# A fused decoder layer: the token pipeline without its loop, and three biases moved from TensorE rows to VectorE additions

## The chip, the cores and the metric

The kernel runs on one core of one Trainium2 chip. The metric is device time in microseconds (us) for one execution; less is better. Engine names in the profile: PE is TensorE (matmuls), PEld its weight loads, DVE VectorE, ACT ScalarE, POOL GpSimd, SP SyncE (it issues most DMAs here).

## The reference, cut to what matters

The input is 64 sequences of 64 tokens of width 256, so 4096 tokens. One decoder layer is computed in float32:

```python
h  = layernorm(x);  x = x + attention(h)            # linear attention, 16 heads of 16, products of two projections
h  = layernorm(x);  x = x + cross_attention(h, ctx) # q = h@Wq+bq, k = ctx@Wk+bk, v = ctx@Wv+bv, output @Wo+bo
y  = layernorm(x);  h = rmsnorm(y);  x = x + y + shared_ffn(h) + routed_ffn(h)     # 32 experts, top 4
```

The biases `bq`, `bk`, `bv` and `bo` are inputs of 256 numbers each, and are added to the projections of the cross attention. As the kernel does it, that attention is computed for each token over its own 16 heads (for every token a 16 by 16 table of scores), which is why many 32 by 32 matmuls appear.

## The kernel before, in words

There are 32 tiles of 128 tokens. A software pipeline works on eight of them at once: at step n each engine does stage A0 for tile n, A1 for tile n-1, A2 for n-2, B for n-3, T1 for n-4, T2 for n-5, C1 for n-6 and C2 for n-7. There are 39 steps (`STEPS = NT + C2`). Each engine has its own function `step(st)` whose parts `if st.on(...)` stand in the order in which that engine runs them; engines wait for each other by counting semaphores (`st.wait("kv_ps", B)` waits until tile n-3 has reached that point). Nothing reorders the work: what stands behind a waiting instruction on its engine waits too.

The helper `pipeline` (L336) writes steps 0 to 9 out, then makes a loop on each engine whose body holds two steps and which runs 11 times (steps 10 to 31), then writes steps 32 to 38 out. Within the loop the wait values come from registers, outside they are constants.

Of the stages, these matter here:

- PE, L543: the query and key products of stage A1, 16 matmuls of 128x128, the first work of a PE step. Each fp32 matmul of the program is two records (x32 for 16).
- PE, L530: `project`, two accumulating matmuls: `v_ps` (TA), `Wo_ps` (S), `wo_ps` (S), `kv_ps` (TA, 512 columns: key and value of the cross attention), `Q_ps` (S, 256 columns).
- PE, L526: `bias`, a matmul of the identity with the bias replicated on all 128 partitions (`b_x`), which opens the accumulation in the PSUM bank, for `Wo_ps`, `kv_ps` and `Q_ps`.
- PE, L588, L605 and L619: one after another 64 matmuls of 32x32 (T2), 16 of 32x64 (A1) and 64 of 32x32 (T1). Each has its own weight load.
- PE, L521: `flip`, two transposes by the identity: of att, x1n (needs ACT's L767), hrow and xn.
- PE, L660: gate and up products of the shared FFN, for which ACT must first have copied hT (L754).
- ACT: at the start of a step it copies key and value from PSUM bank TA into `k_p` and `v_p` (L782 and, by the helper `copy`, L754); then comes the layernorm of stage B up to x1n (L787 to L767). Near the end of a step it copies the query from S into `q_p` (L754), then runs the softmax's exponential (L844, waits for `scm_ok`) and the copy of hT.
- DVE: its step starts with the transposes of pr, q_p and k_p (L960, L970, L977) with the statistics of stage B (L965, L974) between them, and ends with the maximum and the subtraction of the softmax (L1110, L1113) and the top-4 search (L1119 on, waits for `eg_ok` of ACT).

After the pipeline come a planning stage, 160 blocks of 128 rows through the experts (L706 to L734, its own loops) and the final sum over four experts (L1223, L1227). None of these is touched.

Of the kernel before, what the change touches and what calls it, by code (L numbers as in the profile page):

```python
# [24 lines left out]
ALU = mybir.AluOpType  # L25
# [5 lines left out]
D = 256  # L31
H = 16
DK = D // H
# [12 lines left out]
def decoder_layer_kernel(nc, a, out):  # L46
# [24 lines left out]
    with ExitStack() as ctx:  # L71
# [72 lines left out]
        v_p = prod[:, 2, :].rearrange("p (b h i) -> p b h i", b=2, h=H)  # L144
        q_t = prod[:, 3, 0:512].rearrange("p (c h t) -> p c h t", h=H, t=2)
# [190 lines left out]
        def pipeline(eng, step):  # L336
            for n in range(HEAD):
                step(Step(eng, n // 2, n % 2))
            with eng.Fori(HEAD // 2, NT // 2) as half:
                for q in range(2):  # L340
                    step(Step(eng, half, q))
            for n in range(NT, STEPS):
                step(Step(eng, n // 2, n % 2))
# [14 lines left out]
        def token_tiles(eng, step):  # L358

            for q in range(4):  # L360
                step(Step(eng, 0, q, 4))
            with eng.Fori(1, NT // 4) as turn:
                for q in range(4):
                    step(Step(eng, turn, q, 4))

# [134 lines left out]
        def _(pe):  # L500
# [23 lines left out]
            def bias(bank, b):  # L524

                mm(bank, ident[:], b, start=True, stop=False)  # L526

# [5 lines left out]
            def step(st):  # L533
# [26 lines left out]
                if st.on(C1):  # L560
                    st.wait("s_ok", A2)
                    bias(S[:, 2, 0:D], b_x[:, 3, :])
                    st.wait("attT_ok", C1)
                    project(S[:, 2, 0:D], attT, W_o, "Wo_ps", biased=True)
# [57 lines left out]
                if st.on(A2):  # L622
                    st.wait("kv_cp", B)
                    st.wait("v_ok", A1)
                    bias(TA[:], b_x[:, 1:3, :].rearrange("p n d -> p (n d)"))
                    pe.wait_ge(c_in[st.par(A2)], st.dma(A2))
                    project(TA[:], c_t[:, st.par(A2)], lent[:, 2048:3072].rearrange("p (k d) -> p k d", k=KC), "kv_ps", biased=True)
# [6 lines left out]
                if st.on(B):  # L634
                    st.wait("attT_ok", C1)
                    st.wait("s_ok", A1)
                    bias(S[:, 1, 0:D], b_x[:, 0, :])
                    st.wait("x1T_ok", B)
                    project(S[:, 1, 0:D], x1T, W_q, "Q_ps", biased=True)
# [102 lines left out]
        def _(act):  # L742
# [29 lines left out]
            def kv_heads(bank):  # L772
                return bank.rearrange("p (h d) -> p h d", h=H)

            def step(st):
# [3 lines left out]
                if st.on(B):  # L779
                    st.wait("kv_ps", B)  # L780
                    st.wait("kt_ok", B + 2)
                    nc.scalar.copy(k_p[:, st.par(B), :, 0:DK], kv_heads(TA[:, 0:D]))  # L782
                    st.wait("vt_ok", B + 2)
                    copy(v_p[:, st.par(B), :, 0:DK], kv_heads(TA[:, D:2 * D]), "kv_cp")
# [52 lines left out]
                if st.on(B):  # L837
                    st.wait("Q_ps", B)
                    st.wait("qt_ok", B + 2)
                    copy(q_p[:, st.par(B), :, 0:DK], kv_heads(S[:, 1, 0:D]), "Q_cp")  # L840
# [61 lines left out]
        def _(v):  # L902
# [52 lines left out]
            def step(st):  # L955
                if st.on(T2):

                    st.wait("pr_ok", T2)
                    st.wait("av_ps", T2 + 1)
                    nc.vector.transpose(pr_t[:].rearrange("p c i -> p (c i)"), pr.rearrange("p c i -> p (c i)")  # L960
                                        ).then_inc(s["prt_ok"], 1)
# [144 lines left out]
                if st.on(T1):  # L1106
# [7 lines left out]
                       ).then_inc(s["scm_ok"], 1)  # L1114
                if st.on(C1):
# [288 lines left out]
```

## Time and profile before

| | |
|---|---|
| median of 3 runs | 1192.61 us (1189.1 to 1193.74) |
| the profiled execution | 1186.32 us |
| its span, first to last instruction | 1184.6 us |
| mean granted TensorE clock | 0.897 of full speed |
| busy: PE, PEld, DVE, ACT, POOL | 947.7, 758.2, 653.6, 522.4, 437.0 us |

The pipeline takes the span from about 23 to 758 us, the experts from about 785 to 1110 us, the final sum the rest. The share of busy time is a mean over these stages. The 40 slices of the page are 29.6 us each; a digit is the busy share in tenths, and PEclk the clock that TensorE was granted:

```
PE   2668898889999999999999866368888898888400
PEclk9778988989999999999999887669999989999755
DMA  7995143311111111111111213123344434444498
```

Slices 9 to 21 are the loop over steps 10 to 31.

### The profile page before, as it was taken

To read this page: it belongs to the slowest core of one execution; us is meant where nothing else is said; L and a number is where in the kernel's file an instruction comes from. 1 tells how busy PE (TensorE), PEld (TensorE's weight loads), DVE (VectorE), ACT (ScalarE), POOL (GpSimd) and SP (SyncE) were. 2 spreads that over 40 slices of the span, in tenths; PEclk is the share of its full clock that TensorE was granted. 3 is DMA by queue.
4 is the path that set the end of the run, shared out by engine and by line. 5 is a ranking of instruction groups with operands and counts; after the bars stand their busy time and mean duration, and the time that the engine had idled before them with its cause. 6 is when DMAs were issued, how large, how long until landed. Compare 5 with 4: busy or idle time off the path is not lost.

```text
span 1184.6 us, 41590 instructions
## 1 busy us (share of the span) xinstructions
PE 947.7 (80%) x14427; PEld 758.2 (64%) x14428; DVE 653.6 (55%) x2006; ACT 522.4 (44%) x1894; POOL 437.0 (37%) x485
## 2 busy tenths in 40 slices
PE   2668898889999999999999866368888898888400
PEld 2547677668787778787787655346666676666200
DVE  1114565648686867787878566323333333333498
ACT  1235454446465656556565432124444444444200
POOL 4000022343444434444353535714444444444300
PEclk9778988989999999999999887669999989999755
DMA  7995143311111111111111213123344434444498
GB/s 244 428 424 210 41 145 104 104 50 30 45 36 49 31 40 40 49 31 49 31 49 36 73 55 109 54 69 125 128 132 131 136 118 132 133 133 130 163 331 271
DMA packets 82971, 138.86 MB, mean 117 GB/s; under 512 B 14560, under 2 KB 67424, under 8 KB 80864
## 3 DMA queue, kind: packets, MB, share of 16 engines
q1 hardware_dynamic: 62688, 66.64, 19.2%
q0 software_dynamic: 17920, 37.84, 9.2%
q10 hardware_dynamic: 2304, 33.56, 6.7%
q8 instruction: 41, 0.67, 0.2%
q14 instruction: 18, 0.15, 0.0%
HBM read 62.29 MB, written 75.69 MB: 116 GB/s over the span
## 4 chain that ended last, share of the span: by engine, by line
PE 65%; DVE 11%; issue 10%; ACT 6%; DMA 3%; POOL 3%; DVEq 1%; ACTq 1%; SPq 0%; POOLq 0%
PE S L734 7%; PE QQ L715 6%; PE KK L715 6%; PE TA L530 6%; PE S L530 5%; PE QQ L543 5%; PE KK L543 5%; PE TB L660 3%; PE TB L521 3%; DVE w L1227 3%; PE KK L619 2%; PE S L605 2%; PE TA L526 2%; DMA x_t<-in_x 2%; PE QQ L588 2%
## 5 line engine op out<-in xcount | busy, mean ns | idle before, releaser
L1328 POOL DMA_INDIRECT results<-v_s,dcol x160 | 153.5, 959 | 186.5 <-DVE v_s L1189 116.9
L1285 POOL DMA_INDIRECT expert_rows<-hrow,slot x128 | 124.2, 970 | 184.5 <-DVE slot L1105 144.1
L1292 POOL DMA_INDIRECT token_lists<-tid,slot x128 | 123.0, 961 | 39.0 <-issue 39.0
L1300 POOL TENSOR_TENSOR resid<-resid,y 128x256 f32 (+1 forms) x32 | 23.3, 729 | 263.6 <-DVE y L1037 238.0
L734 PE MATMUL S<-w,v_t 128*128 x320 | 106.4, 415 | 0.7 <-DVE v_s L1189 0.7
L1189 DVE COPY v_s<-S 128x256 f32<-128x256 f32 x160 | 67.9, 425 | 61.1 <-PE S L734 50.3
L715 PE MATMUL QQ<-w,kblk 128*128 x320 | 87.6, 399 | 0.0
L715 PE MATMUL KK<-w,kblk 128*128 x320 | 84.6, 387 | 0.0
L1119 DVE MAX8 top<-TB 128x8 f32<-128x32 f32 x32 | 6.4, 200 | 140.6 <-ACT eg L857 140.6
L834 ACT ACTIVATE r_a<-mv_a 128x1 f32<-128x1 f32 x32 | 6.5, 203 | 161.7 <-DVE mv_a L1096 159.1
L543 PEld LDWEIGHTS QQ<-xT,w 128*128 128x128 f32 x512 | 68.2, 208 | 2.8 <-ACT xT L754 0.9
L543 PE MATMUL QQ<-xT,w 128*128 128x128 f32 x512 | 68.3, 291 | 0.5 <-ACT xT L754 0.5
L530 PE MATMUL TA<-w,c_t 128*128 128x512 f32 x128 | 68.5, 662 | 0.0
L729 PE MATMUL S<-ident,ao 128*128 128x128 f32 x160 | 45.0, 281 | 29.3 <-DVE ao L1182 28.9
L1182 DVE TENSOR_TENSOR ao<-QQ,ao 128x128 f32<-128x128 f32 x80 | 23.3, 292 | 75.8 <-ACT ao L884 73.9
L1182 DVE TENSOR_TENSOR ao<-KK,ao 128x128 f32<-128x128 f32 x80 | 23.3, 292 | 74.2 <-ACT ao L884 74.2
L543 PE MATMUL KK<-xT,w 128*128 128x128 f32 x512 | 62.7, 276 | 0.0
L715 PEld LDWEIGHTS QQ<-w,kblk 128*128 128x128 f32 x320 | 57.8, 201 | 4.9
L734 PEld LDWEIGHTS S<-w,v_t 128*128 128x128 f32 x320 | 49.4, 194 | 17.5 <-issue 2.1
L543 PEld LDWEIGHTS KK<-xT,w 128*128 128x128 f32 x512 | 60.2, 193 | 0.0
L754 ACT COPY kblk<-TA 128x256 f32<-128x256 f32 x80 | 29.8, 373 | 68.3 <-PE TA L521 68.2
L715 PEld LDWEIGHTS KK<-w,kblk 128*128 128x128 f32 x320 | 55.0, 192 | 5.2 <-issue 0.2
(228 smaller groups left out, 2305.8 us busy)
## 6 DMA issues: line engine op xcount, KB each, us to landing
expert_rows<-resid ACTq DMA_DIRECT2D x16, 2048.0 KB, 27.2
soft<-expert_rows SPq DMA_DIRECT2D x160, 128.0 KB
w<-results SPq DMA_DIRECT2D x32, 512.0 KB, 4.6
w<-in_w SPq DMA_DIRECT2D x5, 2048.0 KB
x_t<-in_x SPq DMA_DIRECT2D x32, 128.0 KB
c_t<-in_ctxT SPq DMA_DIRECT2D x32, 128.0 KB
out<-soft SPq DMA_DIRECT2D x32, 128.0 KB, 3.5
results<-v_s,dcol POOLq DMA_INDIRECT x160
```

The lines of the kernel that those rows point to most:

```text
L521: last = nc.tensor.transpose(bank[:, k * P:(k + 1) * P], src[:, k * P:(k + 1) * P], ident[:])
L530: last = mm(bank, lhs[:, k, :], w[:, k], start=(k == 0 and not biased), stop=(k == KC - 1))
L543: last = mm(bank[:, (f * KC + c) * P:(f * KC + c + 1) * P], w_f[:, n + f, k, c * P:(c + 1) * P], xT[:, k, :], start=(k == 0), stop=(k == K ...
L660: mm(TB[:, f * P:(f + 1) * P], w_sgu[:, k, f, :], hT[:, k, :], start=(k == 0), stop=(k == KC - 1))
L715: last = mm(bank[:, 0:D], xgT[:, st.par(1), k, :], w13[:, bass.ds(e, 1), k, :].rearrange("p o f -> p (o f)"), start=(k == 0), stop=(k == K ...
L729: nc.tensor.transpose(S[:, st.par(2), 0:P], ag[:, st.par(2), :], ident[:]).then_inc(s["agT_ps"], 1)
L734: mm(S[:, 2 + st.par(3), 0:D], agT[:, st.par(3), :], w2[:, bass.ds(e, 1), :].rearrange("p o d -> p (o d)"), start=True, stop=True).then_in ...
L1182: tt(ag[:, st.par(1), :], (QQ, KK)[st.par(1)][:, FF:2 * FF], sg[:, st.par(1), :], ALU.mult).then_inc(s["ag_ok"], 1)
L1189: nc.vector.tensor_copy(eo[:, st.par(3, 4), :], S[:, 2 + st.par(3), 0:D]).then_inc(s["eo_ok"], 1)
L1285: gp.indirect_dma_start(out=expert_rows_d, out_offset=bass.IndirectOffsetOnAxis(ap=slot[:, st.par(C3), k:k + 1], axis=0), in_=hrow[:, st.p ...
L1292: gp.indirect_dma_start(out=list_d, out_offset=bass.IndirectOffsetOnAxis(ap=slot[:, st.par(C3), k:k + 1], axis=0), in_=tid[:, st.par(C3), ...
L1328: gp.indirect_dma_start(out=results_d, out_offset=bass.IndirectOffsetOnAxis(ap=dcol[:, st.par(SCATTER, 8):st.par(SCATTER, 8) + 1], axis=0) ...
```

## The change

The pipeline's loop is gone: `pipeline` writes all 39 steps out on every engine. The bias matmul stays for `Wo_ps` alone. For key and value a single addition on DVE, with operands TA and `b_x` and results in `k_p` and `v_p` (seen together as `kv_p`), takes the place of ACT's two copies and stands first in DVE's step; for the query another takes the place of ACT's copy and stands between `scm_ok` and the top-4 search. The waits stay those of the copies that they replace.

```diff
+        kv_p = prod[:, 1:3, :].rearrange("p n (b h i) -> p n b h i", b=2, h=H)
...
         def pipeline(eng, step):
-            for n in range(HEAD):
-                step(Step(eng, n // 2, n % 2))
-            with eng.Fori(HEAD // 2, NT // 2) as half:
-                for q in range(2):
-                    step(Step(eng, half, q))
-            for n in range(NT, STEPS):
+            for n in range(STEPS):
                 step(Step(eng, n // 2, n % 2))
...
-                    bias(S[:, 2, 0:D], b_x[:, 3, :])
+                    mm(S[:, 2, 0:D], ident[:], b_x[:, 3, :], start=True, stop=False)
...
-                    bias(TA[:], b_x[:, 1:3, :].rearrange("p n d -> p (n d)"))
                     pe.wait_ge(c_in[st.par(A2)], st.dma(A2))
-                    project(TA[:], c_t[:, st.par(A2)], lent[:, 2048:3072].rearrange("p (k d) -> p k d", k=KC), "kv_ps", biased=True)
+                    project(TA[:], c_t[:, st.par(A2)], lent[:, 2048:3072].rearrange("p (k d) -> p k d", k=KC), "kv_ps")
...
-                    bias(S[:, 1, 0:D], b_x[:, 0, :])
                     st.wait("x1T_ok", B)
-                    project(S[:, 1, 0:D], x1T, W_q, "Q_ps", biased=True)
+                    project(S[:, 1, 0:D], x1T, W_q, "Q_ps")
...
-                if st.on(B):
-                    st.wait("kv_ps", B)
-                    st.wait("kt_ok", B + 2)
-                    nc.scalar.copy(k_p[:, st.par(B), :, 0:DK], kv_heads(TA[:, 0:D]))
-                    st.wait("vt_ok", B + 2)
-                    copy(v_p[:, st.par(B), :, 0:DK], kv_heads(TA[:, D:2 * D]), "kv_cp")
...
-                if st.on(B):
-                    st.wait("Q_ps", B)
-                    st.wait("qt_ok", B + 2)
-                    copy(q_p[:, st.par(B), :, 0:DK], kv_heads(S[:, 1, 0:D]), "Q_cp")
...
             def step(st):
+                if st.on(B):
+                    st.wait("kv_ps", B)
+                    st.wait("kt_ok", B + 2)
+                    st.wait("vt_ok", B + 2)
+                    tt(kv_p[:, :, st.par(B), :, 0:DK], TA[:].rearrange("p (n h d) -> p n h d", n=2, h=H),
+                       b_x[:, 1:3, :].rearrange("p n (h d) -> p n h d", h=H), ALU.add).then_inc(s["kv_cp"], 1)
...
+                if st.on(B):
+                    st.wait("Q_ps", B)
+                    st.wait("qt_ok", B + 2)
+                    tt(q_p[:, st.par(B), :, 0:DK], heads(S[:, 1, 0:D]), heads(b_x[:, 0, :]), ALU.add).then_inc(s["Q_cp"], 1)
```

PE at the end of the loop body before, from the scores of stage T1 on. The same line L526 is the bias matmul; L339 is the loop's own counter and branch:

```order
L619 MATMUL KK<-w 32x32 x64
L526 MATMUL TA<-b_x,ident 128x512
L530 MATMUL TA<-w,c_t 128x512 x2
L521 MATMUL TB<-ident,hrow 128x128 x2
L526 MATMUL S<-b_x,ident 128x256
L530 MATMUL S<-W_q,x1T 128x256 x2
L325 REGISTER_ALU
L521 MATMUL QQ<-ident,xn 128x128 x2
L653 MATMUL S<-w,vblk 32x64 x16
L660 MATMUL TB<-hT,w_sgu 128x128 x4
L530 MATMUL TB<-w_gate,hT 128x32 x2
L666 MATMUL S<-osq,headmask 128x256
L339 REGISTER_ALU
L339 COMPARE_AND_BRANCH
```

The same place of the change (its line numbers are some 5 less), running on into the next step:

```order
L614 MATMUL KK<-w 32x32 x64
L525 MATMUL TA<-w,c_t 128x512 x2
L520 MATMUL TB<-ident,hrow 128x128 x2
L525 MATMUL S<-W_q,x1T 128x256 x2
L520 MATMUL QQ<-ident,xn 128x128 x2
L646 MATMUL S<-w,vblk 32x64 x16
L653 MATMUL TB<-hT,w_sgu 128x128 x4
L525 MATMUL TB<-w_gate,hT 128x32 x2
L659 MATMUL S<-osq,headmask 128x256
L538 MATMUL QQ<-xT,w 128x128 x8
```

Two bias matmuls, the register work and the branch are gone; the order of the rest is the same.

DVE at the turn from one step to the next, before (w stands for the tiles lent from `w2`, among them k_p, v_p and q_p; the names in brackets are the semaphores waited for):

```order
L1113 TENSOR_TENSOR soft<-KK,mx 128x512 [waits pr_ok,mx_ok]
L1119 MAX top<-TB 128x8 [waits eg_ok]
L1122 MAX_INDEX topi<-top,TB 128x8 [waits top_ok]
L1123 TENSOR_SCALAR dl<-top 128x4
L960 STREAM_TRANSPOSE pr_t<-soft 128x512 [waits av_ps,pr_ok]
L965 BN_STATS st_b<-resid 128x6 [waits x1_ok]
L970 STREAM_TRANSPOSE w<-w 128x16x16x2 [waits sc_ps,Q_cp]
L974 BN_AGGR mv_b<-st_b 128x2 [waits st_b_ok]
L977 STREAM_TRANSPOSE w<-w 128x16x16x2 [waits kv_cp]
```

and in the change:

```order
L1099 TENSOR_TENSOR soft<-KK,mx 128x512 [waits pr_ok,mx_ok]
L1104 TENSOR_TENSOR w<-S,b_x 128x16x16 [waits qt_ok,Q_ps]
L1109 MAX top<-TB 128x8 [waits eg_ok]
L1112 MAX_INDEX topi<-top,TB 128x8 [waits top_ok]
L1113 TENSOR_SCALAR dl<-top 128x4
L940 TENSOR_TENSOR w<-TA,b_x 128x2x16x16 [waits vt_ok,kt_ok,kv_ps]
L946 STREAM_TRANSPOSE pr_t<-soft 128x512 [waits av_ps,pr_ok]
L951 BN_STATS st_b<-resid 128x6 [waits x1_ok]
L956 STREAM_TRANSPOSE w<-w 128x16x16x2 [waits sc_ps,Q_cp]
L960 BN_AGGR mv_b<-st_b 128x2 [waits st_b_ok]
```

The query's addition stands ahead of the top-4 search, that of key and value ahead of everything of the new step.

ACT near the end of a step, before:

```order
L767 ACTIVATE xn<-x_t,r_a 128x256 [waits nb_a_ok]
L754 COPY w<-S 128x16x16 [waits qt_ok,Q_ps]
L844 ACTIVATE soft<-soft 128x512 [waits prt_ok,scm_ok]
L754 COPY hT<-TB 128x256 [waits hT_ps]
L754 COPY xT<-QQ 128x256 [waits xT_ps]
```

and in the change:

```order
L760 ACTIVATE xn<-x_t,r_a 128x256 [waits nb_a_ok]
L824 ACTIVATE soft<-soft 128x512 [waits prt_ok,scm_ok]
L747 COPY hT<-TB 128x256 [waits hT_ps]
L747 COPY xT<-QQ 128x256 [waits xT_ps]
```

The exponential and the copy of hT no longer stand behind the wait for `Q_ps`.

## Rows read from the trace of the kernel before

**Rows 1.** Busy time by stretch: steps 7 to 11, then 12 to 31
```profile
core 0: us, PE busy (x) PEld busy (x) DVE busy (x) ACT busy (x) POOL busy (x), PEclk, DMA share, GB/s
148.00:171.80 23.80, 21.06 (x405) 17.07 (x405) 14.28 (x47) 11.39 (x39) 7.53 (x8) 0.86 0.38 119
171.80:197.90 26.10, 22.92 (x406) 18.02 (x406) 14.48 (x47) 11.46 (x39) 9.44 (x11) 0.80 0.42 114
197.90:219.80 21.90, 19.93 (x406) 16.19 (x405) 14.20 (x47) 11.38 (x39) 6.20 (x8) 0.92 0.41 124
219.80:240.40 20.60, 18.94 (x406) 15.66 (x405) 14.71 (x47) 11.29 (x39) 6.98 (x9) 1.00 0.39 118
240.40:266.20 25.80, 21.71 (x406) 16.77 (x405) 14.68 (x47) 11.30 (x39) 12.23 (x13) 0.87 0.15 38
266.20:653.50 387.30, 372.99 (x8081) 308.25 (x8080) 292.42 (x940) 226.72 (x761) 163.90 (x175) 1.00 0.14 40
```

**Rows 2.** DMA by queue, 148 to 262 us: the queue q8 (packets, MB, share)
```profile
q8 instruction: 16, 0.26, 1.0%
```

**Rows 3.** DMA by queue, 262 to 653 us: all the queues
```profile
q0 software_dynamic: 6263, 10.17, 7.9%
q1 hardware_dynamic: 8592, 5.38, 6.3%
```

**Rows 4.** Waits of PE, 148 to 266 us (us in total, times, longest)
```profile
PE KK L619 <- issue: 6.7, 5, 2.1
PE TB L660 <- ACT hT L754: 2.3, 5, 0.5
PE S L605 <- issue: 2.1, 2, 1.4
PE QQ L588 <- issue: 1.9, 1, 1.9
```

**Rows 5.** Waits of PE, 266 to 653 us
```profile
PE TB L660 <- ACT hT L754: 5.4, 19, 0.5
PE S L605 <- issue: 4.0, 5, 1.5
PE QQ L588 <- issue: 1.7, 2, 1.4
```

**Rows 6.** Timeline, PE in step 11 (start, us; idle before in brackets)
```profile
256.04 0.33 PE L619 MATMUL KK<-w 32*32 32x32 f32 x6 [2.10 <-issue]
256.30 2.08 PE L526 MATMUL TA<-b_x,ident 128*128 128x512 f32 x2
```

**Rows 7.** Timeline, a step inside the loop, 539 to 558 us
```profile
542.04 0.20 ACT L787 ACTIVATE r_b<-mv_b 128x1 f32<-128x1 f32 x1 [0.68 <-DVE mv_b L974]
543.13 0.60 ACT L767 ACTIVATE x1n<-resid,r_b 128x256 f32 x1
543.96 0.41 PE L521 MATMUL TB<-ident,x1n 128*128 128x128 f32 x2
551.47 1.12 PE L526 MATMUL TA<-b_x,ident 128*128 128x512 f32 x2
552.43 1.88 PE L530 MATMUL TA<-w,c_t 128*128 128x512 f32 x4
554.37 0.60 PE L526 MATMUL S<-b_x,ident 128*128 128x256 f32 x2
554.43 0.69 DVE L1113 TENSOR_TENSOR soft<-KK,mx 128x512 f32<-128x512 f32 x1
554.80 1.03 PE L530 MATMUL S<-W_q,x1T 128*128 128x256 f32 x4
556.13 0.63 ACT L844 ACTIVATE soft<-soft 128x512 f32<-128x512 f32 x1
557.08 1.16 PE L660 MATMUL TB<-hT,w_sgu 128*128 128x128 f32 x8 [0.45 <-ACT hT L754]
```

**Rows 8.** Waits of DVE, 266 to 653 us
```profile
DVE top L1119 <- ACT eg L857: 77.5, 20, 8.7
```

More of the change, by code:

```diff
@@ L364, in token_tiles, with heads @@
                     step(Step(eng, turn, q, 4))
+        def heads(flat):
+            return flat.rearrange("p (h d) -> p h d", h=H)
         def gate(eng, tick):
@@ L522, in flip @@
                 last.then_inc(s[done], 1)
-            def bias(bank, b):
-                mm(bank, ident[:], b, start=True, stop=False)
             def project(bank, lhs, w, done, biased=False):
@@ L770, in tiles @@
                 return bank.rearrange("p (k t) -> p k t", t=P)
-            def kv_heads(bank):
-                return bank.rearrange("p (h d) -> p h d", h=H)
             def step(st):
```

## The prediction
> **What bounds the kernel now.** I read the stretches first, cutting the trace where PE starts the query products (line 543), once per step. The five stretches from 148.0 to 266.2 us are steps 7 to 11, the last row is steps 12 to 31 taken together [rows 1]. The last row is the loop in its steady state: 387.3 us for 20 steps, 19.37 us a step, PE busy in 372.99 of them (96%), DVE in 76%, ACT in 59%, at a granted clock of 1.00. PE sets the pace there. The five rows above hold the same work (405 or 406 matmul records each against 8081/20 = 404), and yet they take 23.8, 26.1, 21.9, 20.6 and 25.8 us, together 118.2, or 23.64 a step: 4.27 us more than in the loop. Steps 7 to 9 are written out, steps 10 and 11 are the loop's first turn.
>
> What differs is seen in two more views. In the DMA queues, q8 carries instructions: 16 packets, 0.26 MB in 148 to 262 us [rows 2], so 52 KB a step. The records say whose they are: 405 matmuls and 405 weight loads a step would be 64 bytes each, which no other engine with its few dozen operations can fill. From 262 to 653 us that queue does not appear at all [rows 3]: the loop's two steps stay in PE's instruction memory and are fetched once. In the waits of PE, the time without any other releaser ("issue") in front of the small matmuls of lines 619, 605 and 588 is 6.7 + 2.1 + 1.9 = 10.7 us in the five steps, 2.14 a step [rows 4]; in the loop it is 4.0 + 1.7 = 5.7 in 20, 0.29 a step [rows 5]. These are the places where 64 matmuls with 64 weight loads of their own run in little more than a microsecond, so that instructions are used up fastest. One such hole is 2.10 us long, in the middle of line 619, and the two bias matmuls behind it then take 2.08 us [rows 6], where in the loop the same two take 1.12 [rows 7]: after the hole the granted clock is at the lower of its two levels (1.2 instead of 2.4 GHz). PEclk of the five rows says how much that is: 0.14 x 23.8 + 0.20 x 26.1 + 0.08 x 21.9 + 0 + 0.13 x 25.8 = 13.7 us, 2.73 a step [rows 1]. Holes and clock give 2.14 - 0.29 + 2.73 = 4.58 us, the measured difference being 4.27. So the price of a step whose instructions are fetched is explained by two things that hang together.
>
> It is not the DMA load of that time: the slow step at 240.4 to 266.2 us has a DMA share of 0.15, as the loop has (0.14), and the cheapest of the five had 0.39 [rows 1].
>
> **The change part by part.** *The loop written out.* Twenty steps that ran from resident instructions become steps that fetch 52 KB each. Nothing in the change shortens PE's stream but four bias records and their loads (8 of some 810), so the fetches stay 3.2 a step and fall at other places of each next step; five steps hold 16 of them, nearly one full turn of that pattern, and I take their mean. Price: 23.64 - 19.37 = 4.27 us a step, 20 x 4.27 = +85.4 us. The bounds by the rows of single steps: the three cheapest average 22.1, the three dearest 25.2 [rows 1]. That the branch and the register work go is worth nothing I can find: in the loop PE already waits on "issue" for 0.29 us a step only.
>
> A rule speaks against this reading. The Trainium skill, "Runtime: NRT & Kernel Launch", section "Instruction fetch mechanics", has the sequencer fetch the next block while it runs the present one, calls the cost of a block boundary mostly hidden, and says that kernels prefer full unrolling. By the rule the +85.4 would be about 0. The trace does not agree where the small matmuls stand: it has the 2.14 us a step of holes [rows 4].
>
> *The bias matmuls.* At full clock the key and value bias takes PE from 551.47 to 552.43, 0.96 us, the query bias from 554.37 to 554.80, 0.43 us [rows 7]. Both are on PE, the engine that paces: -1.39 us a step.
>
> *The additions on DVE.* DVE has no row of such an addition. The nearest is line 1113, a tensor_tensor of 128x512 out of PSUM, 0.69 us [rows 7]; the query's half of that size is then at least half, 0.35 us, and at most 0.69. DVE is busy 292.42/20 = 14.6 us a step [rows 1] and waits 77.5/20 = 3.9 us ahead of the top-4 search for ACT's `eg` [rows 8]. The query's addition stands just there, so it costs nothing as long as that cover lasts. The key and value addition stands first and pushes what follows by 0.69 us: the statistics of stage B, for which ACT waits (0.68 us in front of line 787), so x1n, ready at 543.13 + 0.60 = 543.73, comes at 544.4, and PE, which starts its transpose at 543.96, waits [rows 7]. That gives back up to 0.69 us a step. I take all of it; the other end is 0.
>
> *ACT without its copies.* The exponential of line 844 started at 556.13 although its input was there at 554.43 + 0.69 = 555.12: it stood behind the query's copy, and the copy of hT behind it; PE waited 0.45 us for hT [rows 7], as it did in each of the five fetching steps (2.3/5 = 0.46) [rows 4]. Now it waits only for DVE, at 555.12 + 0.69 = 555.81, 0.32 us earlier. In a fetching step DVE has more room, since PE comes late, and I take the wait as gone: -0.46 us. In a step without holes only the 0.32 would be gained in all, since PE, arriving 1.39 - 0.69 = 0.70 us sooner, would wait for hT longer: DVE's chain sets that step. So the saving a step is 1.39 + 0.46 - 0.69 = 1.16 us, with ends 0 (DVE's chain holds everything) and 1.85 (x1n not late).
>
> **The sum.** A step: 23.64 - 1.16 = 22.48 us. Steps 12 to 31: 20 x (22.48 - 19.37) = +62.2. Steps 7 to 11: 5 x -1.16 = -5.8. The few steps that have these biases while the pipeline fills or drains wait mostly for chains that the change leaves; -2, between 0 and -8. After the pipeline nothing changes. Together +54.4 us: 1186.3 + 54.4 = 1240.7 for the profiled execution. That execution was 6.3 us under the median of the runs, so the median becomes 1192.6 + 54.4 = **1247 us**. With the mean of the three cheapest or three dearest steps in place of 23.64 it is 20.94 or 24.04 a step, 1216 or 1278 us: the forecast's own range.
>
> **Rivals.** *A: the fetches are hidden, and the kernel is faster.* If in a long straight stream the next block arrives before PE asks for it, the twenty steps keep 19.37 us and gain 0.32 to 1.85 each: -6.4 to -37, with -7.8 for the others 1178 to 1148, say 1165 us. It is decided where a fetch takes less time than PE needs for the block before it. For it: the rule above, and steps 7 to 11 as the only witnesses. Against it: all five had holes, the one at 240 to 266 us at a DMA share of 0.15. Chance 0.09.
>
> *B: holes without clock loss.* Step 10 (219.8 to 240.4) had a clock of 1.00 and took 20.6 us. If the holes stay too short for the clock to fall: 1.85 - 1.16 = +0.69 a step, +13.8 - 7.8 = +6, 1199 us. Against it: four of five steps lost clock, and PE, with 1.39 us less to do, has more idle time, not less. Chance 0.08.
>
> *C: DVE becomes the bound too.* If its key and value addition delays x1n and the softmax behind it so that nothing of the bias work is gained and 0.69 is added: 24.33 a step, 20 x 4.96 + 5 x 0.69 = +103, 1295 us. For it: in a step without holes DVE's chain is already as long as PE's. Against it: the 3.9 us of waiting that DVE still has. Chance 0.13.
>
> **How the numbers follow.** The forecast has 0.70. The range from 1203 to 1282 us takes in the forecast's own and leaves out A, most of C and part of B, some 0.2 in all. About 0.5% is what a measurement of this kernel can tell from no change, 6 us. Faster: A and the edge of B, 0.10. Within 0.5%: the rest of B's lower part, 0.05. Slower: 0.85.
>
> **What would show it.** In the profile after: q8 with about 3.2 packets a step through the whole pipeline, some 64 more packets (1.0 MB); "issue" ahead of the small matmuls near 2 us a step there; PEclk near 0.87 in slices that read 9 before; no bias matmul but that of `Wo_ps`; steps of 22 to 23 us; DVE's wait for `eg` still there; PE waiting for x1n, not for hT. If the fetches are there and the holes are not, A is right and my reading of the five steps is wrong. If steps are near 22.5 but the saving came out as 0 or 1.85, a size was off. If DVE shows no wait ahead of its top-4 search, it is C.

## The result, and the profile after

| | before | the change |
|---|---|---|
| median of 18 runs each | 1193.21 us (1187.15 to 1198.57) | 1201.68 us (1194.89 to 1209.11) |
| ratio, 95% interval | | 1.0078 (1.0054 to 1.0102) |
| the profiled execution | 1186.32 us | 1203.34 us |
| its span | 1184.6 us | 1201.7 us |
| mean granted TensorE clock | 0.897 | 0.866 |

The change makes the kernel 0.8% slower, 8.5 us by the medians. The prediction was 1247 us, +54, with a range from 1203 to 1282; 1201.68 lies just below it. The sign was right and the size was not.

The page of the change, its span, the first part, two rows of the 40 slices (30.0 us each) and two DMA queues:

```profile
span 1201.7 us, 40600 instructions
...
PE 937.1 (78%) x14299; PEld 744.6 (62%) x14300; DVE 677.2 (56%) x2070; ACT 502.0 (42%) x1798; POOL 435.9 (36%) x485
...
PE   3658989998898999989889966548888998888400
...
PEclk8778989988899898899989976559899999899755
...
q8 instruction: 104, 1.70, 0.6%
q14 instruction: 38, 0.31, 0.1%
```

The page before had 41 packets on q8. The 63 that have come are the twenty written-out steps. A packet is 1.70 MB / 104 = 16.3 KB, so 256 records of 64 bytes. PE's clock row, which read 9 through slices 9 to 21 before, now alternates between 8 and 9 there.

The stretches of the change, cut as in [rows 1]: steps 7 to 11 in one, then steps 12 to 31.

```profile
143.69:249.47 105.78, 94.87 (x2002) 76.73 (x2001) 76.48 (x245) 53.79 (x176) 38.58 (x42) 0.92 0.40 114
249.47:670.40 420.93, 380.82 (x8001) 307.28 (x8000) 305.26 (x980) 214.82 (x701) 167.09 (x179) 0.91 0.13 40
```

So 21.16 us a step in steps 7 to 11 (before 23.64) and 21.05 in steps 12 to 31 (before 19.37), there at a clock of 0.91 where it was 1.00. Measured against [rows 1] the difference is made up like this: the start of step 7 comes 4.3 us sooner, steps 7 to 11 give 118.2 - 105.8 = 12.4 us, steps 12 to 31 cost 420.9 - 387.3 = 33.6, and what follows is 0.2 longer: +17.1 us in the two spans. (The profiled execution before was 6.9 us under its median, that of the change 1.7 over.)

The waits of PE in steps 12 to 31 of the change (us in total, times, longest), which answer to [rows 5]:

```profile
PE KK L614 <- issue: 30.8, 20, 2.3
PE QQ L583 <- issue: 4.6, 6, 1.2
PE S L600 <- issue: 2.6, 4, 1.1
PE TB L520 <- ACT x1n L760: 0.3, 1, 0.3
```

Line 614 is the old line 619, the T1 scores. It has a hole, an idle stretch put down to `issue`, in every one of the twenty steps; all the holes are 38.0 us, 1.90 a step. Step by step they are 1.4, 2.9, 2.7, 1.2, 1.6, then 1.7, 2.7, 2.7, 0.8, 1.9, then 1.4, 2.5, 2.9, 1.0, 1.2, then 1.4, 3.2, 2.8, 1.1, 1.1 us: a pattern of five steps that comes four times. At 3.2 blocks a step the borders of the blocks fall at nearly the same places again after five steps, so this ties the holes to the blocks. Nothing is left of the wait for hT, and PE waits for x1n once, for 0.3 us. The waits of DVE there, which answer to [rows 8]:

```profile
DVE w L1104 <- PE S L525: 50.6, 19, 4.3
DVE top L1109 <- ACT eg L837: 45.7, 20, 2.6
DVE mx L1096 <- PE KK L614: 7.3, 10, 1.2
```

DVE's 3.9 us a step of waiting for `eg` are now 2.5 us for the query's projection and 2.3 for `eg`. It has room.

One turn from a step to the next in the timeline of the change (start, us; idle time before in brackets). It starts with the top-4 search and the key and value addition behind it:

```profile
566.73 0.20 DVE L1109 MAX8 top<-TB 128x8 f32<-128x32 f32 x1 [2.26 <-ACT eg L837]
567.38 0.68 DVE L940 TENSOR_TENSOR w<-TA,b_x 128x512 f32<-128x512 f32 x1
570.68 0.60 ACT L760 ACTIVATE x1n<-resid,r_b 128x256 f32<-128x256 f32 x1
571.33 0.20 PEld L520 LDWEIGHTS TB<-ident,x1n 128*128 128x128 f32 x2 [0.31 <-ACT x1n L760]
576.76 0.32 PE L614 MATMUL KK<-w 32*32 32x32 f32 x14
578.47 1.16 PE L614 MATMUL KK<-w 32*32 32x32 f32 x114 [1.39 <-issue]
579.56 3.36 PE L525 MATMUL TA<-w,c_t 128*128 128x512 f32 x4
583.14 1.18 PE L525 MATMUL S<-W_q,x1T 128*128 128x256 f32 x4
```

After 14 of the 128 records PE stands still for 1.39 us. The projection behind it, 1.88 us at full clock [rows 7], then takes 3.36. The addition takes 0.68 us, as priced.

### The profile page after: what moved, and what is told of

Same layout as the page of the kernel before. It is cut to its first block, busy times and chain, and to the rows that moved or that the text cites. A ratio compares the mean times of both kernels' runs of the same rounds, so it can differ in the third digit from the quotient of the medians.

```text
span 1201.7 us, 40600 instructions
## 1 busy us (share of the span) xinstructions
PE 937.1 (78%) x14299; PEld 744.6 (62%) x14300; DVE 677.2 (56%) x2070; ACT 502.0 (42%) x1798; POOL 435.9 (36%) x485
## 4 chain that ended last, share of the span: by engine, by line
PE 72%; issue 10%; DVE 8%; DMA 3%; POOL 3%; ACT 3%; ACTq 1%; DVEq 0%; SPq 0%; POOLq 0%
PE TA L525 9%; PE S L727 7%; PE S L525 7%; PE QQ L708 6%; PE KK L708 6%; PE QQ L538 5%; PE KK L538 4%; PE KK L614 4%; PE QQ L583 3%; PE TB L520 3%; PE TB L653 3%; PE S L600 3%; DVE w L1217 3%; DMA x_t<-in_x 2%; PE S L722 2%
## 5 line engine op out<-in xcount | busy, mean ns | idle before, releaser
L1290 POOL TENSOR_TENSOR resid<-resid,y 128x256 f32<-128x256 f32 x32 | 23.1, 723 | 285.0 <-DVE y L1023 269.7
L525 PE MATMUL TA<-w,c_t 128*128 128x512 f32 x128 | 101.3, 936 | 0.1
L614 PE MATMUL KK<-w 32*32 32x32 f32 x4096 | 53.3, 204 | 45.6 <-issue 45.6
L614 PEld LDWEIGHTS KK<-w 32*32 32x32 f32 x4096 | 46.0, 115 | 51.0 <-issue 49.0
```

Source lines behind the costliest of these rows:

```text
L525: last = mm(bank, lhs[:, k, :], w[:, k], start=(k == 0 and not biased), stop=(k == KC - 1))
L614: last = mm(KK[r, c * PADW:(c + 1) * PADW], q_t[r, c].rearrange("p h t -> p (h t)"), k_t[r, c].rearrange("p h t -> p (h t)"), start=True, ...
```

## The experiments

Each kernel was timed against the kernel before on the same chip; the ratio is to that. The chips differ: the kernel before had medians of 1209.72, 1202.33, 1199.40 and 1190.99 us in the four series. Steps are cut in each trace as in [rows 1]; "holes" are the idle stretches of PE over 0.3 us that the profile puts down to `issue`, in steps 12 to 31.

### First series: the loop and the biases apart

`loop_dvebias` is the change with its loop put back, `unroll_pebias` the kernel before with the first hunk of the change alone, both by this edit in `pipeline` (one way or the other):

```diff
-            for n in range(STEPS):
+            for n in range(HEAD):
+                step(Step(eng, n // 2, n % 2))
+            with eng.Fori(HEAD // 2, NT // 2) as half:
+                for q in range(2):
+                    step(Step(eng, half, q))
+            for n in range(NT, STEPS):
```

> The change without its unrolling: the loop over steps 10 to 31 is back, the three biases stay additions on VectorE. Theory (fetch theory: a step whose instructions are fetched costs some 3.8 us more, by holes in the small matmuls and a lower clock after them; the bias move saves up to 1.85 us of PE time a step): no instruction packets on q8 during the loop, granted clock 1.00 there, and a step of 17.5 us if PE alone sets it, or 18.3 to 18.9 us if the chain through VectorE (its step, exponential, copy of hT, gate product) does; so 1145 to 1172 us, most likely 1165. Rival (the bias move is worth nothing on the path, the unrolling costs the whole 8 us): 1190 to 1195 us.

> The unrolling alone: all 39 steps written out, biases on PE and copies on ScalarE as before. Fetch theory: steps of 12 to 31 rise from 19.37 to about 22.9 us (19.37 - 0.29 + 3.8), so 1193 + 70 = about 1263 us; with the price read from five steps of the kernel before (4.27) 1278. Rival (bias move worth nothing, so the change's small loss is all of the unrolling): 1200 to 1205 us.

Measured: `unroll_pebias` 1251.83 us, ratio 1.0356 (1.0314 to 1.0397), less than the theory's 1263 us although this chip is slower; 105 packets on q8, 22.43 us a step in steps 12 to 31. `loop_dvebias` 1241.71 us, 1.0267 (1.0226 to 1.0308), where 1145 to 1172 us were expected, and slower than the change that it was to undo: 22.73 us a step. The instruction queue of `loop_dvebias` over its steps 12 to 31, all inside the loop:

```profile
q8 instruction: 89, 1.46, 1.5%
```

The waits of PE in the same steps:

```profile
PE QQ L543 <- issue: 26.4, 10, 3.0
PE KK L619 <- issue: 25.6, 19, 2.3
```

The loop of the kernel before had no q8 there [rows 3]; this one, with 16 instructions fewer in its body on PE, fetches 8.9 blocks a turn, 4.45 a step, more than the 3.2 of the written-out code. Beside the hole in the T1 scores it has one that straight code has not: ten times, once a turn, PE stands 2.6 us ahead of line 543, the first work behind the branch back. "A loop stays resident" was taken for a property of the loop. It is not, and that had to be settled before anything could be read out of a loop.

Two loops between the two forms ran beside them. `loop_from_20` loops over steps 20 to 31 only:

```diff
-            for n in range(STEPS):
+            for n in range(20):
+                step(Step(eng, n // 2, n % 2))
+            with eng.Fori(20 // 2, NT // 2) as half:
```

> The change with steps 0 to 19 and 32 to 38 written out and a loop over 20 to 31, so that 10 of the 20 steps in question fetch. Fetch theory: halfway between the looped and the written-out kernel with the biases on VectorE, about 1184 us; q8 silent in the second half of the pipeline alone. Rival (something else than fetching, such as register work of the loop, sets the difference): no proportion to the number of fetching steps, but a jump at the loop.

`loop_of_4` has four steps in a turn, over steps 12 to 31 (the two input DMAs then choose their buffer by `st.par(0)`):

```diff
...
+            with eng.Fori(3, NT // 4) as turn:
+                for q in range(4):
+                    step(Step(eng, turn, q, 4))
```

> The change with a loop whose body holds four steps (steps 12 to 31, five turns). Four steps are about 12.7 blocks of 16 KB; the two-step body, 6.4 blocks, stayed resident in the kernel before. Fetch theory: if the body does not fit, q8 shows some 3.2 packets a step in every turn, and the time is that of the written-out kernel, 1202 us, or up to 10 us more if the taken branch stalls the fetch as well. Rival (the body still fits, or a loop as such is what is cheap): 1165 to 1175 us.

Measured: `loop_from_20` 1230.05 us, 1.0164 (1.0121 to 1.0208), 117 packets; `loop_of_4` 1237.30 us, 1.0251 (1.0202 to 1.0301), 113 packets. Both loops fetch in every turn. For the four-step body that was foreseen, its time was not: 1202 to 1212 us, some 1.008 to 1.016 of the kernel before, were expected. `loop_from_20` was meant to give half of what the loop gives, and since its loop wasn't resident it says nothing on that.

### Second series: where the loop's body lies

In the compiled programs PE's two-step body before runs from instruction 5340 to 7004, that of `loop_dvebias` from 5284 to 6932. Both are 6.4 to 6.5 blocks of 256 long; how many blocks such a body touches, 7 or 8, hangs on where it starts. The theory: with 7 it stays, with 8 it is fetched anew each turn. `loop_dvebias_pad90` is `loop_dvebias` with 90 increments of a semaphore that nobody waits for at the start of PE's program, which move the body to 5374; `before_pad165` and `before_pad60` are the kernel before with 165 (body at 5505) and 60 (5400) of them; `after_again` is the change itself.

```diff
+            for _ in range(90):
+                gate(pe, s["tick"])
```

> The change itself once more, on the same chip as the three kernels beside it, so that all are compared on one chip. First result: ratio 1.0078. Theory (the chip sets the cost of a fetch little): 1.005 to 1.012 again. Rival (fetch stalls differ from chip to chip): up to 1.02.

> The looped kernel with the biases on VectorE, with 90 semaphore increments put at the very start of PE's program, where PE waits for data anyway; nothing else. Placement theory: the loop body of 1648 instructions (6.4 blocks of 256) stays in PE's instruction memory only if it touches at most seven blocks; in the run without the increments it began some 50 to 90 instructions short of a block's end and so touched eight, and q8 fetched through the whole loop. Shifted by 90 it touches seven: no packet on q8 during the loop, 35 to 41 in all, clock 1.00, a step of 17.5 us (PE alone) to 18.9 us (chain through VectorE), ratio 0.96 to 0.985 to the kernel before, against 1.0267 without the increments. Rival (the looped kernel was slow for another reason, such as VectorE's additions with the loop's register work): still 1.02 to 1.03 and still 130 packets.

> The kernel before with 165 semaphore increments at the start of PE's program, and nothing else. Placement theory: its body of 1664 instructions, which touched seven blocks, now ends in an eighth: q8 fetches in every turn (about 130 packets in all instead of 41), steps of 23 to 24 us instead of 19.4, ratio 1.05 to 1.08. Rival: 165 instructions in a place where PE waits cost nothing, ratio 0.997 to 1.005.

> Control for the two kernels beside it: the kernel before with 60 such increments. By the placement theory its body still touches seven blocks: 41 packets on q8, ratio 0.997 to 1.003. If the increments as such cost or move something, this shows it: above 1.01.

Measured: `after_again` 1212.17 us, 1.0085 (1.0055 to 1.0115), the result again. `loop_dvebias_pad90` 1195.35 us, 0.9943 (0.9916 to 0.9970): the same arithmetic as `loop_dvebias`, 90 instructions more, and 3.2% off the ratio. The packets are as expected (41), the gain is not: 19.81 us a step where 17.5 to 18.9 were expected, and a ratio above the 0.985 that the theory allowed. Its DMA queues over steps 12 to 31:

```profile
q0 software_dynamic: 6224, 10.14, 7.7%
q1 hardware_dynamic: 8320, 5.25, 6.3%
```

No q8. `before_pad165` 1291.61 us, 1.0744 (1.0701 to 1.0787); its steps 12 to 31 take 23.75 us each at a clock of 0.91, where [rows 1] has 19.37 at 1.00. They are the row of this stretch, columns as in [rows 1]:

```profile
274.80:749.70 474.90, 407.39 (x8080) 332.00 (x8081) 291.21 (x933) 227.70 (x754) 166.57 (x178) 0.91 0.12 36
```

and the instruction queue of `before_pad165` in it:

```profile
q8 instruction: 89, 1.46, 1.4%
```

That the fetches come and go with the placement alone is shown in both directions. `before_pad60` kept its loop (41 packets, none in steps 12 to 31) but took 1219.26 us, 1.0139 (1.0097 to 1.0182), where no cost was expected. Its step 7 starts at 163.1 us instead of 148.0, and its steps 12 to 31 take 20.16 us. Moving the code costs something besides fetches in the loop; in these steps the clock is 0.97, against 1.00 in [rows 1]. See the third series and the last section.

### Third series: is PE the pacer, and can the holes be filled

`loop_nobias_pad90` is the kernel before with ACT's copies and its loop resident, without the bias matmuls of key, value and query and without anything in their place: bq, bk and bv are left out. If PE's stream sets the step, it must gain 1.39 us in each.

```diff
-                    bias(TA[:], b_x[:, 1:3, :].rearrange("p n d -> p (n d)"))
...
-                    bias(S[:, 1, 0:D], b_x[:, 0, :])
```

> The kernel before with the query, key and value biases left out altogether (the output lacks bq, bk and bv), the copies on ScalarE as before, and 90 increments at the start, so that PE's stream is that of loop_dvebias_pad90 and its body stays resident. What the two bias matmuls alone are worth, with nothing added to VectorE. Theory (PE sets the step once nothing is added to VectorE): 1.39 us a step less, some 18.0 us, ratio 0.970 to 0.982. Rival (the chain through VectorE or ScalarE is already as long as PE's): step of 18.7 us or more, ratio 0.99 to 1.0, as with the biases on VectorE (0.9943).

Measured: 1195.21 us, 0.9969 (0.9945 to 0.9993). Its steps 12 to 31 take 19.52 us. Waits of PE there:

```profile
PE QQ L523 <- ACT xn L767: 12.0, 12, 1.1
PE QQ L590 <- issue: 8.9, 9, 2.1
PE TB L660 <- ACT hT L754: 4.7, 18, 0.5
```

With the matmuls gone PE waits for ACT's xn instead, 0.6 us a step, a wait that [rows 5] does not have. In the resident loop PE was busy 96% of the time and still hardly paced it: another chain, through ACT, is about as long. And `issue` in front of line 590 is 8.9 us though nothing was fetched. That belongs to the placement and not to the missing matmuls: `before_pad30` below, with its body 4 instructions earlier and all its biases, has 10.0 us there.

`loop_dve_moved` is `loop_dvebias_pad90` with the key and value addition moved back behind the statistics of stage B, and A's statistics ahead of the causal mask:

```diff
-                    tt(kv_p[:, :, st.par(B), :, 0:DK], TA[:].rearrange("p (n h d) -> p n h d", n=2, h=H),
...
                     nc.vector.bn_aggr(mv_b[:], st_b[:]).then_inc(s["mv_b_ok"], 1)
+                if st.on(B):
...
+                    tt(kv_p[:, :, st.par(B), :, 0:DK], TA[:].rearrange("p (n h d) -> p n h d", n=2, h=H),
...
-                    tt(sm.rearrange("p j c l -> p j (c l)"), S[:, :, 0:2 * KC * L],
...
                     nc.vector.bn_aggr(mv_a[:], st_a[:]).then_inc(s["mv_a_ok"], 1)
+                if st.on(A1):
...
+                    tt(sm.rearrange("p j c l -> p j (c l)"), S[:, :, 0:2 * KC * L],
```

> loop_dvebias_pad90 with two pieces moved on VectorE: the key and value addition from the head of the step to behind the statistics of stage B, and the statistics of stage A0 ahead of the causal mask. In loop_dvebias_pad90 PE waited 14.8 us for xn and 6.5 us for x1n in 20 steps, 1.06 us a step; both come from those two statistics. Theory (that chain sets the step): steps of 18.5 to 19.0 us instead of 19.8, ratio 0.972 to 0.985. Rival (the waits only move to kv_cp, which PE needs for the value projection, or to the mask): 0.990 to 1.0.

Measured: 1186.58 us, 0.9901 (0.9871 to 0.9931), against 0.9943 with the additions where the change has them; steps of 19.50 us. That is the rival's range and not the theory's: other waits took the place of those that went. The waits for xn and x1n that `loop_dvebias_pad90` had, 14.8 and 6.5 us in steps 12 to 31, are gone; waits for hT (9.2 us) and `issue` in front of the query's projection (6.5) stand in their place:

```profile
PE TB L660 <- ACT hT L754: 9.2, 13, 0.8
PE QQ L590 <- issue: 8.0, 6, 2.3
PE S L532 <- issue: 6.5, 10, 0.9
PE S L607 <- issue: 3.7, 4, 1.1
```

`unroll_kv_between` is the change with the key and value projection (4 records of 128x512, 1.88 us at full clock) moved ahead of the T1 scores, between those and the small matmuls of A1:

```diff
                     last.then_inc(s["s_ps"], 1)
+                if st.on(A2):
...
+                    project(TA[:], c_t[:, st.par(A2)], lent[:, 2048:3072].rearrange("p (k d) -> p k d", k=KC), "kv_ps")
                 if st.on(T1):
...
                     last.then_inc(s["sc_ps"], 1)
-                if st.on(A2):
...
-                    project(TA[:], c_t[:, st.par(A2)], lent[:, 2048:3072].rearrange("p (k d) -> p k d", k=KC), "kv_ps")
```

> The change with one group moved on PE: the key and value projection (1.7 us of 512-column matmuls, few instructions) from behind the scores of stage T1 to ahead of them, so that it stands between the 16 matmuls of 32x64 and the 64 of 32x32. Fetch theory (a hole is the part of a fetch that the matmuls in front of it don't cover): the hole in front of the second half of the scores, 1.5 us a step in the change, shrinks below 0.8, packets stay 3.2 a step, the granted clock rises to 0.95 or more in the pipeline, ratio 0.985 to 1.0 against 1.008. Rival (a fetch costs the same wherever it falls): holes only move, ratio 1.005 to 1.015.

Measured: 1180.96 us, 0.9843 (0.9812 to 0.9875), at the lower edge of what the theory gave, with the same 104 packets. Its steps 12 to 31 take 20.50 us at a clock of 0.95. Waits of PE there:

```profile
PE QQ L583 <- issue: 11.1, 10, 1.9
PE TB L653 <- ACT hT L747: 10.0, 12, 1.1
PE S L600 <- issue: 5.1, 5, 1.4
PE QQ L520 <- ACT xn L760: 4.5, 5, 1.0
...
PE KK L619 <- issue: 1.0, 2, 0.6
```

The T1 scores (now line 619) had 30.8 us of holes and have 1.0. The order alone took 2.3% off the ratio of the change. In steps 12 to 31 it takes 0.55 us a step less than the change: all the holes together went from 1.90 us a step to 1.01, and the loss to the clock (one minus the granted clock, unrounded, times the length) from 1.96 to 1.02, but PE now waits 0.74 us a step for ACT, where the change has 0.02. That is 11.0 of the 22.9 us between the two spans; 11.2 more lie behind the start of step 32, and 1.4 in steps 7 to 11.

`before_pad30` is the kernel before with 30 increments.

> A second control: the kernel before with 30 increments. With 60 the body stayed resident (41 packets) and the time was yet 1.0139. If increments as such cost, 30 give about 1.007; if it was the place of the fetches in the steps that fill the pipeline (4 to 6 of them took 64 us instead of 54), 30 may give anything from 0.995 to 1.015, with the difference in the fill and not in the loop.

Measured: 1206.15 us, 1.0036 (1.0005 to 1.0067). 41 packets; step 7 starts at 152.6 us, steps 12 to 31 take 20.38 us. So moving the code by 30 instructions costs 0.4% and by 60 costs 1.4%, with no fetch in the loop. The expectation put the difference into the fill; of the 26.2 us between the spans of this trace and the one before, 20 lie in steps 12 to 31, where the holes are 0.76 us a step (0.29 before) and the clock is 0.96. (This execution was 6.3 us over its median, the one before 6.9 under.)

`before_pad30` is also the nearer reference for `loop_nobias_pad90` and `loop_dve_moved`, which ran on the same chip with bodies at 5374 to its 5370. Against it the ratios are 0.9969 / 1.0036 = 0.993 and 0.9901 / 1.0036 = 0.987. So leaving the bias matmuls out of a resident loop is worth some 8 to 11 us (10.9 by the medians), more than the 0.3% against the kernel before, and still a quarter at most of the 32 x 1.39 = 44 us that they take.

### Fourth series: the two causes together

`unroll_nobias` is `unroll_pebias` without the three biases (bq, bk and bv are left out, ACT copies as before). `unroll_pebias_again` ran beside it on the same chip.

> All 39 steps written out, the query, key and value biases left out (the output lacks bq, bk and bv), copies on ScalarE. In the resident loop the same omission was worth 0.3% (0.9969), because PE waited for xn instead. Theory (written out, the holes make PE's stream the longest again, so its 1.39 us a step count in full): 1.0356 falls by 32 x 1.39 = 44 us at the most and 28 at the least (20 steps), ratio 0.998 to 1.012, near the change (1.008), which then pays nothing for VectorE's additions. Rival (the loss of unroll_pebias lies elsewhere, such as in that chip): above 1.02.

> unroll_pebias once more, beside unroll_nobias on one chip. Same code as the run with ratio 1.0356: 1.030 to 1.040 if the price of the unrolling does not depend on the chip. Rival: 1.01 to 1.03, that chip's fetches having been dearer.

Measured: `unroll_nobias` 1213.07 us, 1.0172 (1.0132 to 1.0211); `unroll_pebias_again` 1239.89 us, 1.0409 (1.0357 to 1.0461). The bias matmuls, worth 4 to 11 us in the resident loop, are worth 26.8 us in written-out code. That is just under the 28 to 44 expected, and the ratio lies above the theory's 1.012 and below the rival's 1.02. The price of the unrolling came again on another chip, just above the range expected (1.040). Waits of PE in steps 12 to 31, first in `unroll_pebias_again`:

```profile
PE KK L614 <- issue: 29.3, 19, 2.7
PE TB L655 <- ACT hT L749: 9.0, 20, 0.5
PE S L600 <- issue: 3.4, 4, 1.1
```

then in `unroll_nobias`:

```profile
PE KK L614 <- issue: 29.0, 20, 2.4
PE TB L653 <- ACT hT L747: 8.3, 19, 0.5
PE QQ L583 <- issue: 4.4, 5, 1.4
```

Every step has its hole in line 614 whatever the biases do. The wait for hT, 0.4 us a step, stays in both, since both keep ACT's copies; the change has none. With PE held up by 2 us a step the wait for xn is gone and PE's stream counts again, though not in full: between the two traces steps 12 to 31 differ by 22.03 - 21.35 = 0.68 us of the 1.39, the clock being 0.91 without the matmuls and 0.93 with them.

The last two put the orders together: `loop_moved_between` is `loop_dve_moved` with the projection moved as in `unroll_kv_between`, and `unroll_moved_between` is `unroll_kv_between` with DVE's moves of `loop_dve_moved`. Their edits are the two diffs of the third series, both in each kernel.

> loop_dve_moved (0.9901) with the key and value projection ahead of the scores on PE as in unroll_kv_between (0.9843). Theory (in the resident loop there are no fetches to hide, so the move has nothing to give): 0.985 to 0.995. Rival (the move helped by another way than the fetches, such as an earlier kv_ps and hT): 0.965 to 0.98.

> unroll_kv_between (0.9843) with the two moves on VectorE of loop_dve_moved. There PE still waited 4.5 us for xn and 10.0 for hT in 20 steps. Theory (part of these waits goes, 5 to 10 us): 0.976 to 0.984. Rival (holes set the steps): 0.984 or more.

Measured: `loop_moved_between` 1169.67 us, 0.9817 (0.9775 to 0.9859); `unroll_moved_between` 1168.01 us, 0.9795 (0.9756 to 0.9833). The first lies between what its theory and its rival gave, the second where its theory had it. Both beat both kernels, and their intervals overlap: with this order the loop is worth nothing that these runs can tell. Steps 12 to 31, first of `loop_moved_between` (from 250.00 us), then of `unroll_moved_between`:

```profile
250.00:638.10 388.10, 355.65 (x8002) 293.74 (x8002) 307.38 (x980) 211.87 (x701) 168.44 (x181) 0.99 0.14 41
```

```profile
252.00:642.20 390.20, 358.44 (x8003) 298.59 (x8003) 303.64 (x980) 214.52 (x701) 168.59 (x181) 0.98 0.16 44
```

19.40 and 19.50 us a step; 41 and 104 packets. This also limits what `unroll_kv_between` shows: in the resident loop, where there is no fetch to hide in steps 12 to 31, moving the projection still took the ratio from 0.9901 to 0.9817, nearly all of it before step 12 (steps 7 to 11 from 22.72 to 21.17 us, where instructions are fetched; step 7 itself 7.8 us sooner), and only 0.10 a step in the loop; the two traces are of different chips. That fits better cover for the fetches, which those early steps have too. A shorter way through the filling pipeline would look alike, and no run takes the two apart.

## Why the prediction was wrong

One table answers for it: the four forms, against the kernel before on the same chip:

| | biases on PE | biases on DVE |
|---|---|---|
| resident loop | 1 | 0.9943 (with 90 increments) |
| written out | 1.0356, 1.0409 | 1.0078, 1.0085 |

In us of the kernel before on their chips, writing the pipeline out costs 43.1 and 48.7, moving the biases in written-out code gives back some 33 to 39 (between chips), and the sum is 9.3 to 10.2. The two parts do not simply add: in a resident loop moving the biases gives 7 us, and with the biases on DVE writing out costs 1212.17 - 1195.35 = 16.8 us on one chip.

**The mechanism of the fetches: right.** 3.2 packets a step to the end of the pipeline, 63 more on q8 (64 were forecast), holes of 1.90 us a step in front of the small matmuls (2.14 in the five steps read), the clock at 0.91 (near 0.87 was forecast), no wait for hT.

**The price of a step that is fetched, 4.27 us: the step that failed.** The 85.4 us of the sum were 43 to 49, that is 2.2 to 2.4 a step by the ratios, and 22.43 - 19.37 = 3.06 and 22.03 - 19.37 = 2.66 by the traces of `unroll_pebias` and its repeat against [rows 1] (whose execution was the faster side of the kernel before). The price was read from steps 7 to 11, and these are dearer than later steps with the same fetches: in `unroll_pebias` 24.21 against 22.43, in `unroll_pebias_again` 23.67 against 22.03. The two stretches of the latter:

```profile
147.30:265.65 118.35, 103.65 (x2022) 83.18 (x2021) 71.40 (x235) 57.00 (x191) 41.69 (x45) 0.88 0.33 100
265.65:706.20 440.55, 394.86 (x8081) 321.68 (x8080) 284.62 (x940) 227.62 (x761) 166.15 (x178) 0.93 0.13 39
```

Both parts of the price were read too large. The clock costs 2.73 us a step in steps 7 to 11 of either run, as in the kernel before, but 1.96 (`unroll_pebias`) and 1.54 (its repeat) in steps 12 to 31: 0.8 to 1.2 us too much. The holes are 2.89 and 2.49 us a step early and 1.82 and 1.74 later, where 2.14 were taken: 0.3 to 0.4 too much. Against the ratios there is a third part: the 19.37 us of the resident step come from an execution 6.9 us under the median, with a clock of 1.00. Why the early steps have both longer holes and a lower clock is open. Their DMA share is higher, 0.33 against 0.13, but steps 7 to 11 of the change have 0.40 and take 21.16 us, so it isn't that alone. I had set that load aside by looking at single steps within the five, whose holes vary anyway; five steps were too few and lay at the edge of the regime.

**The saving, 1.16 us a step: close, slightly low.** Forecast -23.2 - 5.8 - 2 = -31 us; measured some -33 to -39. Its parts: the bias matmuls were given 1.39 us a step and brought 26.8 us on one chip, 0.84 for each of the 32 tiles. Moving the copies off ACT brought the ratio from 1.0172 to 1.0078 or 1.0085, 10 to 11 us or 0.33 a tile, but between series on different chips; -0.46 for hT was forecast, and the wait is gone. The 0.69 us that x1n was to come late did not come: PE waits for x1n 0.3 us in all. That PE reaches the place late itself would explain it; no run tests it.

**Steps 7 to 11, -5.8 us: too small.** They gave 12.4 by the two traces, 2.5 a step; with the biases on PE they had not only the wait for hT but the lower clock as well (0.88 in `unroll_pebias_again`, 0.92 in the change). `after_again` has 22.02 us a step there, so the size wanders between executions.

**DVE and the rivals.** C is out: DVE still waits 4.8 us a step in two places. A is out: the fetches are not hidden. Here the Trainium skill's "Runtime: NRT & Kernel Launch", section "Instruction fetch mechanics", is to be read beside the rows: it calls the cost of a block boundary mostly hidden and prefers full unrolling. For this order of work the runs disagree, 1.0356 and 1.0409 for unrolling alone. For the order of `unroll_moved_between`, where the 288 matmul records of the small matmuls no longer stand in a row but fall into 160 and 128, they come near it: 0.9795 written out against 0.9817 looped. B named nearly the right time (1199 us) by the wrong way: holes without a loss of clock. The clock was lost (1.96 us a step).

**What was said of the loop,** that DVE's chain sets a step without holes, was half right: PE at 96% busy was not the sole pacer, as `loop_nobias_pad90` shows. Its waits name chains through ACT to xn and hT. DVE stands in the one to xn and x1n, since moving its statistics in `loop_dve_moved` took those waits away. And that the loop stays resident was taken as its nature, when it was an accident of placement: had the biases been moved alone, without unrolling, the kernel would have been 2.7% slower instead of 0.6% faster, for no reason that its arithmetic shows.

## What to carry to other kernels

When a price is read from a few steps, check that they are like the steps it is applied to in clock and load, not only in their instructions; here the largest term came out at nearly twice its size. Look at the instruction queue of both kernels before reading any small difference in a TensorE loop, as 90 idle instructions moved this one by 3%. Try a long matmul between groups of tiny ones: ahead of and within the tiny ones PE stood waiting while their instructions were fetched, and with the new order it no longer mattered whether the code was looped.

## What the runs showed that I had not expected

**A loop body's placement decides whether it stays.** Positions of PE's two-step body in instructions from the start of its program, as compiled, with q8's packets in the whole run:

| kernel | body | length | packets |
|---|---|---|---|
| loop_dvebias | 5284 to 6932 | 1648 | 130 |
| before | 5340 to 7004 | 1664 | 41 |
| before_pad30 | 5370 to 7034 | 1664 | 41 |
| loop_dvebias_pad90, loop_nobias_pad90, loop_dve_moved, loop_moved_between | 5374 to 7022 | 1648 | 41 |
| before_pad60 | 5400 to 7064 | 1664 | 41 |
| before_pad165 | 5505 to 7169 | 1664 | 131 |
| loop_from_20 | 13464 to 15112 | 1648 | 117 |

Lay borders every 256 instructions, the first at any place from 165 to 220 of this count, and the bodies with 41 packets touch 7 blocks and the other three 8. The offset is fitted to these rows, so the rule is shown in its effect and only argued in its form. A body that doesn't stay is fetched in every turn, 89 packets in ten turns, 4.45 a step, and costs more than straight code (22.73 us a step in `loop_dvebias` against 21.05 in the change). These are 8.9 packets a turn for the eight blocks that the body touches; what the ninth is stays open. The Trainium skill's section named above says that a taken branch to a target outside the current window of two pages forces a fetch before execution goes on. The 2.6 us in front of line 543, once a turn in `loop_dvebias`, agree with the fetch; the window does not agree with the resident loops, whose branch goes back over 6.4 to 6.5 blocks without a packet.

**Stalls without a fetch.** In resident loops PE stands for 1.5 to 3 us now and then ahead of the small matmuls of lines 590 and 607 with no packet on q8, more so in shifted code. In the twenty steps of `before_pad60` the waits of PE have the first row below, where the kernel before has 1.7 us for the same matmuls [rows 5]; the second is the row of this stretch, columns as in [rows 1]:

```profile
PE QQ L590 <- issue: 11.0, 7, 3.0
```

```profile
282.50:685.80 403.30, 382.60 (x8082) 314.42 (x8080) 292.55 (x940) 226.50 (x761) 164.52 (x176) 0.97 0.14 38
```

The clock falls in these loops too, to between 0.96 and 0.99 in the six kernels with a moved body that stays. With such stalls, the clock and a slower fill 60 idle instructions cost 1.4%. What the stalls are stays open; no run took them away.
